# Attention and feed-forward on one core: seven heads of every item get their row maxima subtracted on GpSimd, and head and end of the program are reordered

### Which function is being tuned?

```
x = x + attn0(layernorm(x))   # 16 heads of 8; logits = q k^T / sqrt(8) - softplus(alpha_h) * |i - j|
x = x + tanh(layernorm(x) @ w @ aux1 @ aux2 + bias)
x = x + attn1(layernorm(x))   # keys, values through a latent of 32; scores / sqrt(128) * exp(-0.01 |i - j|)
x = x + ffn1(layernorm(x))    # [x, -x] @ +-1 (512), relu, @ +-1 (512), relu, @ +-1 (128)
```

### What does the change do?

The strings `SHIFT` get a fourth letter, G: POOL writes the negative maxima as f32 and then adds them to the scores in place, two instructions of 128 x 256 on POOL (`pool_subtract`). Seven heads of every item become G. Over the 256 heads, P goes from 104 to 40, D from 104 to 64, A from 48 to 40, and G is 112. `SHIFT_LAG` now holds for G as well, and all slots, shared banks and lags are set anew.

At the start, POOL clears and fills `sel` (before DVE and ACT), the k and q copies of `pe_first` are shared by ACT and DVE, the q of item 0 comes ahead of the distance tables on DVE, and ACT makes 11 of the 16 distance tables. At the end the last item has functions of its own: its sums are copied and transposed in two halves, its hidden layers are written once by ACT as f32 and split by DVE into high and low part in buffers of their own (`fh_last`, `fr_last`), and PE starts on the high part before the low part is there.

```
-ADIST_ACT = 6
+ADIST_ACT = 11
...
-SHIFT = ("PPAD" "DPAP" "PPDD" "PAPD", "PDDD" "PDAP" "PADD" "ADPD")
+SHIFT = ("GADG" "GAGG" "GDPP" "PGAD", "GDDA" "PDGG" "PGDA" "GGGD")
...
-SHIFT_LAG = ("2311211323211233", "2223232123211322")
+SHIFT_LAG = ("1221132213313222", "1321122223212212")
...
+    def pool_subtract(pool, c):
+
+        in_order("G", c)
+
+        r = c % RING
+        pool.wait_ge(shift_b, shifts("AG", c + 1))
+        for t in range(QT):
+            sh = pool.tensor_scalar(scored[:, r, t, :], scored[:, r, t, :], negbias[:, 2 * r + t:2 * r + t + 1], 1.0,
+                                    ALU.add, ALU.mult)
+        sh.then_inc(shift_g, 1)
...
-            if c >= 1 and shift_of(c - 1) != "D":
+            if c >= 1 and shift_of(c - 1) in "PAG":
                 pool_shift(pool, c - 1)
+            for k in range(max(c - 5, 0), c):
+                if shift_slot(k) == c and shift_of(k) == "G":
+                    pool_subtract(pool, k)
...
+    def dve_last_hidden(dve, g):
+
+        l, k = g // 2, 2 * (g % 2)
+        dve.wait_ge(last_sb, g + 1)
+        hi, full = fh_last[:, l, 0, k:k + 2, :], fr_last[:, g, :].rearrange("p (k c) -> p k c", k=2)
+        dve.tensor_copy(hi, full).then_inc(last_hi, 1)
+        dve.wait_ge(last_hi, g + 1)
+        dve.tensor_tensor(fh_last[:, l, 1, k:k + 2, :], full, hi, ALU.subtract).then_inc(last_lo, 1)
...
+    def act_last_hidden(act, g):
+
+        act.wait_ge(last_h, g + 1)
+        act.activation(fr_last[:, g, :], bank[bank_of(f"h{g}", LAST)][:, :], ACT.Relu,
+                       scale=s2_cols[:, g // 2:g // 2 + 1]).then_inc(last_sb, 1)
...
         act_hidden(act, a, 3)
+        act_last_acc(act, 1)
+        act_hidden(act, b, 0)
         act_att(act, c)
-        act_hidden(act, b, 0)
         act_hidden(act, b, 1)
+        act_last_ft(act)
+        act_last_hidden(act, 0)
+        act_last_hidden(act, 1)
         act_hidden(act, b, 2)
-        act_ft(act, c)
         act_hidden(act, b, 3)
-        for g in range(4):
-            act_hidden(act, c, g)
+        act_last_hidden(act, 2)
+        act_last_hidden(act, 3)
...
-        for n in range(4):
+        for n in (0, 2):
             act_first(act, n)
         act_norm_attention(act, 1)
+        act.wait_ge(softplus, 2)
+        act.activation(al_warm[:, :], al_tmp[:, 2, :], ACT.Exp)
         for n in range(H - ADIST_ACT, H):
             act_adist(act, n)
```

More of the change, by code:

```diff
@@ L111, in shifts @@
 def shifts(kind, c):
-    return sum(shift_of(k) == kind for k in range(c))
+    return sum(shift_of(k) in kind for k in range(c))
 def layer_of(item):
@@ L352, in program @@
     shift_a = sem("shift_a")
+    shift_g = sem("shift_g")
     turned = sem("turned")
@@ L684, in pe_iteration, with pe_last_acc, pe_last_in @@
                         pe_weights(pe, n)
+    def pe_last_acc(pe, r):
+        b = TURNED_ACC[r]
+        pe.wait_ge(last_acc, r + 1)
+        bank_free(pe, b)
+        for t in range(QT):
+            mm = pe.transpose(bank[b][:, t * P:(t + 1) * P], acc_sb[:, r * T + t * P:r * T + (t + 1) * P], ident[:, :])
+        mm.then_inc(last_acct, 1)
+        last_reader[b] = (att_ready, LAST + 1) if r else (last_att, 1)
+    def pe_last_in(pe, p):
+        if p == 0:
+            pe.wait_ge(last_hi_in, 1)
+            bank_free(pe, bank_of("h0", LAST))
+            bank_free(pe, bank_of("h1", LAST))
+        else:
+            pe.wait_ge(f_lo, B)
+        for g in range(2):
+            for j in range(2):
+                k0 = (2 * g + j) * P
+                mm = pe.matmul(bank[bank_of(f"h{g}", LAST)][:, j * T:(j + 1) * T], w_ff0[:, k0:k0 + P], fx16[:, p, :],
+                               start=(p == 0 and j == 0), stop=(p == 1), skip_group_check=True)
+            if p == 1:
+                mm.then_inc(last_h, 1)
@@ new lines, in pe_last_deep @@
+    def pe_last_deep(pe, g, half, p):
+        b = bank_of(f"h{g}", LAST)
+        pe.wait_ge(last_lo if p else last_hi, half + 1)
+        if half == 0 and p == 0:
+            bank_free(pe, b)
+        for j in range(2):
+            k0 = (2 * (g % 2) + j) * P
+            for k in (2 * half, 2 * half + 1):
+                mm = pe.matmul(bank[b][:, j * T:(j + 1) * T], w_ff1[:, k, k0:k0 + P], fh_last[:, 0, p, k, :],
+                               start=(half == 0 and p == 0 and j == 0 and k == 0), stop=(half == 1 and p == 1 and k == 3),
+                               skip_group_check=True)
+        if half == 1 and p == 1:
+            mm.then_inc(last_h, 1)
+            last_reader[b] = (last_sb, g + 1)
@@ new lines, in pe_last_out @@
+    def pe_last_out(pe, half, p):
+        b = bank_of("out", LAST)
+        pe.wait_ge(last_lo if p else last_hi, half + 3)
+        if half == 0 and p == 0:
+            bank_free(pe, b)
+        for t in range(QT):
+            for k in (2 * half, 2 * half + 1):
+                mm = pe.matmul(bank[b][:, t * D:(t + 1) * D], fh_last[:, 1, p, k, t * P:(t + 1) * P], w_ff2[:, k, :],
+                               start=(half == 0 and p == 0 and t == 0 and k == 0),
+                               stop=(half == 1 and p == 1 and k == 3), skip_group_check=True)
+        if half == 1 and p == 1:
+            mm.then_inc(h2_ps, 1)
```

227 lines of the change are left out of this document (152 added, 75 removed), and 6 rows, old and new, of the table FIRST.

### Where does the old version spend its time?

The page is one execution under the profiler, slowest core; times in us unless marked ns, Lnnn a source line. Parts: engine busy times, 40 slices in busy tenths (PEclk is TensorE's granted clock), DMA queues, the critical chain, the costliest instruction groups (busy, mean ns, idle before and its releaser), DMA issues.

```text
span 383.6 us, 11252 instructions
## 1 busy us (share of the span) xinstructions
PE 349.2 (91%) x3664; PEld 260.0 (68%) x3664; DVE 314.3 (82%) x1508; ACT 295.7 (77%) x646; POOL 134.6 (35%) x354
## 2 busy tenths in 40 slices
PE   6588999999999999999999989999899999989774
PEld 4356767777776767676767768777686776767554
DVE  7755899989999999999999998789787888976451
ACT  5956788887879787877878789788987888787552
POOL 2224334343343423343333353444534334333010
PEclk9878999999999999999999999999999999999997
DMA  5103412120213030303212121211122200000000
GB/s 138 54 7 105 104 57 65 48 82 31 74 40 109 18 99 13 100 15 98 75 39 64 48 57 56 58 41 50 37 70 57 59 13 0 17 2 16 2 15 27
DMA packets 29655, 19.79 MB, mean 52 GB/s; under 512 B 4055, under 2 KB 25758, under 8 KB 29598
## 3 DMA queue, kind: packets, MB, share of 16 engines
q1 hardware_dynamic: 29032, 18.82, 16.7%
q10 hardware_dynamic: 566, 0.26, 0.3%
HBM read 10.16 MB, written 8.91 MB: 50 GB/s over the span
## 4 chain that ended last, share of the span: by engine, by line
PE 41%; DVE 5%; issue 4%; ACT 4%; POOL 0%; ACTq 0%; DVEq 0%
PE bank L507 10%; PE bank L545 8%; PE bank L519 8%; PE bank L504 3%; PE bank L482 3%; PE bank L496 2%; PE bank L564 2%; PE bank L624 2%; ACT fr L939 2%; PE bank L556 1%; PE bank L527 1%; DVE scored L760 1%; PE bank L579 1%; DVE rden L800 1%; DVE fh L1160 1%
## 5 line engine op out<-in xcount | busy, mean ns | idle before, releaser
L946 ACT ACTIVATE probs<-bank 128x512 f32<-128x512 f32 x256 | 147.9, 598 | 49.0 <-PE bank L504 24.5
L760 DVE CUSTOM_DVE_ANT_0 scored<-bank,decay 128x256 f32<-128x256 f32 x256 | 93.5, 419 | 18.0 <-PE bank L482 17.1
L760 DVE CUSTOM_DVE_ANT_0 scored<-bank,adist 128x256 f32<-128x256 f32 x256 | 93.2, 418 | 13.6 <-PE bank L482 11.7
L507 PE MATMUL bank<-ident,scored 128*128 128x128 f32 x608 | 90.9, 277 | 2.9 <-ACT probs L946 1.5
L507 PEld LDWEIGHTS bank<-ident,scored 128*128 128x128 f32 x608 | 67.5, 141 | 23.6 <-issue 16.8
L776 DVE TENSOR_SCALAR scored<-scored,mx 128x256 f32<-128x256 f32 x208 | 69.6, 383 | 0.3
L519 PE MATMUL bank<-probs,vpad 128*32 128x256 f32 x1024 | 69.4, 389 | 0.0
L504 PE MATMUL bank<-ident,scored 128*128 128x128 f32 x416 | 63.3, 275 | 0.0
L1147 POOL TENSOR_SCALAR negmax<-mx 128x2 f16<-128x2 f32 x104 | 23.6, 226 | 93.1 <-DVE mx L760 92.4
L504 PEld LDWEIGHTS bank<-ident,scored 128*128 128x128 f32 x416 | 49.5, 143 | 1.3
L954 ACT ACTIVATE scored<-scored,negbias 128x256 f32<-128x256 f32 x96 | 43.8, 515 | 1.1 <-POOL negbias L1147 1.1
(11 more groups left out here) (180 smaller groups left out, 442.4 us busy)
## 6 DMA issues: line engine op xcount, KB each, us to landing
dqk<-parts SPq DMA_DIRECT2D x120, 64.0 KB, 2.0
stack<-dqk SPq DMA_DIRECT2D x30, 256.0 KB, 2.9
out_dram<-outb SPq DMA_DIRECT2D x8, 128.0 KB, 2.6
x_sb<-in_L_attn_x_dram SPq DMA_DIRECT2D x1, 640.0 KB, 4.6
x_sb<-in_L_attn_x_dram SPq DMA_DIRECT2D x1, 256.0 KB, 4.5
bool_raw<-in_L_ffn_k_dram SPq DMA_DIRECT2D x1, 256.0 KB, 3.4
w_raw<-in_L_attn_qkv_w_dram ACTq DMA_DIRECT2D x1, 128.0 KB, 3.0
x_sb<-in_L_attn_x_dram SPq DMA_DIRECT2D x1, 128.0 KB, 2.8
```

The source lines that it names most:

```text
L507: mm = pe.transpose(dst, src, ident[:, :])
L760: red = dve.tensor_tensor_reduce(scored[:, r, t, :], bank[c % QUAD][:, t * T:(t + 1) * T], tab[:, (1 - t) * P:(1 - t) * P + T], 1.0, NEG_B ...
L946: act.activation(probs[:, c % RING, :, :], turn_bank(c)[:, :].rearrange("p (a c) -> p a c", a=2), ACT.Exp).then_inc(probs_ready, 1)
```

### What were the times without the change?

| what | value |
|---|---|
| median of 3 runs | 383.53 us (383.49 to 386.5) |
| the profiled execution, its own time | 385.39 us |
| its span, first to last instruction | 383.6 us |
| PE busy | 349.2 us (91% of the span) |
| DVE busy | 314.3 us (82%) |
| ACT busy | 295.7 us (77%) |
| POOL busy | 134.6 us (35%) |
| mean granted TensorE clock | 0.981 of full speed |

### What did the forecast say?

PE was taken as the bound, with DVE 1.5 us an item behind in layer 0. Gains of 10 us (14.5 less 4.5 of waits), 1 at the start and 6 at the end made 17, for 366.5 us; 80% range 356 to 380.

### What happened to the run time?

Change in run time: -6.2%.

| | before | after |
|---|---|---|
| median of 4 runs each on the same chip, us | 383.75 | 360.18 |
| lowest to highest, us | 383.49 to 386.50 | 360.05 to 361.70 |
| ratio, 95% interval | | 0.938 [0.933, 0.9429] |
| the profiled execution's own time, us | 385.39 | 360.05 |
| its span, us | 383.6 | 358.3 |

The change made the kernel 6.2% faster. The forecast of 366.5 us was 6.3 us too slow; the range of 356 to 380 holds the time.

The account below looks back on a forecast made before the run.

Parts of the forecast that it names:

- Layer 0: Fewer P heads save PE 1.15 us an item, new waits cost 0.3; items of 17.8 to 18.4 us.
- Between the layers: Three items between layers 0 and 1: 1.0 us gained each, 0.7 on PE, up to 2.0 on DVE, less 0.3 waits.
- Late layer 1: Five late items: 3.5 us from fewer P heads, less waits; fewer D and A heads costed at nothing.
- The last item: The forecast counted seven layer-0 items, together giving 8.0 us from fewer P heads, before 0.3 us an item of waits.
- The start: Up to item 1's scores: 1 us gained, from a loss of 2 to a gain of 3; first exponential 2 us later.
- The end: From the last values on: 6 us gained (3 to 8), by a separate projection bank and an earlier, split feed-forward.
- One addition: Each new G-head addition on POOL takes 0.5 us, between 0.35 and 0.74; POOL at 65 to 70% of the span.
- DVE and POOL in each other's way: POOL's additions delaying DVE's D instructions: costed at nothing, with 1 us an item as the other end.
- POOL is not full but late: Rival, 20%: 1 us of waits per item loses the middle's 14.5 us; only the ends gain, 376.5 us.
- POOL becomes the bound: Rival, 8%, slower: POOL full, break-even at 0.82 us an addition; 411 us at 0.95.
- The sign by which the forecast would have been wrong upwards: Additions of 0.8 us, or PE waits naming POOL's `scored` with over 10 us in all.
- All of it: Rival, 15%: 14.5 us in the middle, 3 at the start, 8 at the end; 358 us or less.

Follow-up runs that it names:

- order_alone: The changed kernel with the kinds and lags of the kernel before, so no G heads; new slots, banks, start and end kept: 380.53 us.
- l1_old_order: The changed kernel with layer 1's slots and shared banks as before the change; new kinds and lags kept: 377.37 us.
- l1_d8: The changed kernel with three G heads of each layer-1 item turned into D, eight D heads as before: 366.67 us.
- adist6: The changed kernel with six distance tables on ACT instead of eleven: 357.23 us.
- old_end: The changed kernel with the end functions and end banks of the kernel before: 365.28 us.
- g_alone: The kernel before with only the new kinds, lags and POOL's subtraction; old slots, banks, start and end: 391.33 us.
- pool_load: The changed kernel with one more 128 x 256 addition per G head on POOL, into an unread scratch tile: 384.68 us.

### Why was the prediction right, and where it was not?

Right in its sign and its range; by its profiled execution, 368.4 forecast and 360.05 measured, 8.3 us were missed. The median's miss is 6.3 only by luck: the 1.86 us that the forecast took off belong to the profiled execution before, and the one after stands at its median. Term by term:

- **Layer 0: the size right, by two misses that cancel.** Six items at 0.85 (1.15 less 0.3) are 5.1; 5.45 measured. Items are 18.06 us (17.8 to 18.4 forecast) with PE busy for 97.5% of them. But PE's busy time fell by 0.85 an item, not by 1.15, and its idle time did not rise by 0.3: it went from 3.06 to 2.70 us over the six. The weight loads did wait 1.7 us for POOL's `scored` and 1.3 for `negmax`, of which 0.6 us shows as a wait of the matmuls. In return PE waited 0.7 us for DVE's maxima where it was 1.6.
- **Between the layers.** 2.1 forecast, 3.3 measured. PE's idle time is 3.75 us before and after; the gain is all PE's busy time. So neither the relief of DVE nor the new waits, both part of this term, show in the net.
- **Late layer 1: the step that failed.** 2.0 forecast, 8.9 measured. The step reads "Beyond the items between the layers I cost both at nothing, since PE covers them", and the new order of slots and banks had no term in the middle at all. PE's 1.1 us of idle time an item stood in the earlier trace rows (22.61 of 23.69), and the text let it stand as fixed; 4.5 us of it went in the five items. The other 2.4 us: no new waits came (1.5 were charged), and PE's busy time fell by 4.4 instead of 3.5. The runs show that the 4.5 us took both conditions. The three waits of before go with the new order: order_alone does not have them, with DVE's old load, and l1_old_order has them, with DVE relieved. But with the old load on DVE the new order has waits of its own, 3.6 us of idle PE in l1_d8 and 4.6 in order_alone, and only the lighter DVE of the new kinds is without them. That DVE is the cause is shown by name for 2.4 us of l1_d8, and stays open for order_alone. In lengths: the new kinds in the old order give 122.13, the new order with DVE's old load 114.58 and 110.97, the two together 106.97.
- **The last item.** The forecast counts seven items of layer 0 where the windows have six. Its seventh, 0.85, can only be set against the window of the last item, which gave 0.1; 0.9 of that window belongs to the end (below), so that up to the last values it lost 0.8.
- **The start.** 1 forecast, 2.3 measured, by the steps named: the exponential 1.6 us later, item 1's scores at 41.13 (41 to 42 forecast), which is 1.3 of the 2.3. That ACT's five more tables were a loss is shown by adist6, which gives 2.95 back; the forecast charged 2.6 us for them.
- **The end.** 6 forecast. From the last values on, as the forecast counts, 6.1 measured: 1.9 up to the projection and 2.0 from there to the first layer, both as forecast, and 2.2 behind it, of which some 0.8 is the clock. From the last copy on it is 5.2, and 5.1 by old_end.
- **One addition.** 0.5 forecast, 0.487 measured; POOL at 71% of the span, 65 to 70 forecast.
- **DVE and POOL in each other's way.** Left at nothing, with the D rows' longest 1257 ns to be no worse: it is 646, and the score operation's longest 426. By the rule of the Trainium skill (SBUF — State Buffer, Who interferes with whom) a two-port instruction of DVE waits until an instruction of GpSimd that got the shared ports first is over. The trace agrees: before, each of the 14 D instructions over 400 ns began inside a two-input instruction of POOL and ended 0.15 us after it, and so did three of the four after, behind a low half; the fourth (577 ns) began inside a new addition. The longest one after, the first of the two D instructions here:

```profile
217.96 1.18 POOL L1325 TENSOR_TENSOR fh<-fr,fh 128x512 f16<-128x512 f32 x1
...
218.63 0.91 DVE L885 TENSOR_SCALAR scored<-scored,mx 128x256 f32<-128x256 f32 x2
```

So the long rows come in the main from POOL's old two-input work, not from the additions. The longest fell because none now begins in the first 0.5 us of such an instruction; where the slots put them did that, and not the forecast's reason that an addition is short.

**The rivals.** "POOL is not full but late" had 20% and 376.5 us. Its mechanism is real: it is what g_alone and l1_old_order measure, at 391 and 377 us, and what the new order avoids. "POOL becomes the bound" was modelled wrongly: it put the break-even at 0.82 us an addition, where POOL is full. pool_load comes to some 0.73 (1.5 times 0.487) and has lost all of it, with POOL at 89% of layer 0. Here lateness decided before fullness; the change had less margin than the text said. The sign by which the forecast would have been wrong upwards, over 10 us of PE waiting for POOL's `scored`, holds: 3.4 after, 16.9 and 7.4 in pool_load. "All of it" (358 or less, since DVE's 27 us would fall on the path) came nearest in its reason: a part did, in layer 1, together with the new order.

### What carries over to other kernels?

Before you cost a change at nothing because the bound engine covers it, look at that engine's idle time and at the names of its waits. Here PE was idle for 5% of layer 1, in three waits that the new order took away, and a DVE that was 82% busy beside it would have made others. Work moved to an in-order engine with room needs its queue set anew, since what counts is what stands ahead of the moved work: the same kinds gained some 20 us in one order (order_alone to after) and lost 7.5 in another (before to g_alone). And price such an engine's margin by adding work to it: here 50% more of the new work took the whole gain.

### What did the runs show of the hardware?

- GpSimd's addition of a per-partition scalar to a 128 x 256 tile, with a second operation, took 482 ns in the median (471 to 894), against a mean of 737 for a two-input addition of the same size.
- DVE's score operation, which reads one operand from PSUM, kept its median (419 to 420 ns) and its longest (427 before, 426 after) with POOL at 71% of the span instead of 35%.
- DVE's subtraction of 128 x 256 in place takes 348 ns in the median. Each one that took over 400 ns, up to 1257, had begun inside an instruction of GpSimd and ended 0.15 us after it: 14 before, all beside two-input instructions of 0.67 to 1.25 us, and four after, one of them beside a new addition.
- Of the eight DMA issues of item 1's q and k on SP, seven took 0.60 to 0.61 us each in both kernels; the second took 1.90 us before and 0.74 after, which makes 6.42 and 5.26 us in all. No run shows why.
